# Where raw expert weights land before they are split, how far GpSimd runs behind ScalarE, and the order of the routing steps

## The chip, the cores and the metric

The kernel runs on one core of one Trainium2 chip. The metric is the device time of one execution in microseconds, the median of several runs. The engines are TensorE (PE; its weight loads are PEld), VectorE (DVE), ScalarE (ACT), GpSimd (POOL) and SyncE (SP), which only issues DMAs here. ACT and POOL issue some DMAs too, each from its own queue.

## What is computed

Two layers, each of a cross attention and a feed-forward network, on x of 16 blocks of 128 rows by 256 columns, with a context of the same shape. The change touches the first layer only:

```python
x = x + L0_xattn(layernorm(x), ctx, ctx, Wh, wg, wo, gamma, beta)
    # Q,K,V = x,ctx,ctx @ Wh (2 heads of 128); scores summed over the 16 blocks, times a decay mask
    # A = max(|sum|, 1); O = A @ V; Y = norm(O)*gamma+beta; out = (relu(x@wg) * Y) @ wo
x = x + L0_ffn(layernorm(x), ...)
    # router: 8 experts, the best 2 of each row, softmax weights over the two
    # expert: silu(x@w_gate) * (x@w_up) @ w_down, 176 hidden columns each
    # plus a shared expert of 352 hidden columns times sigmoid(x@shgate)
x = x + L1_xattn(...)     # softmax attention, layer norm over a block, projection
x = x + L1_ffn(...)       # weights and activations rounded to few levels
```

## The kernel before

`first_layers` and `last_layers` each hand every engine one program, written out by hand. The helper `steps(eng, count, stages)` (L48) unrolls a software pipeline: for each iteration it calls each stage function with its lag, in the order of the list; all ordering between engines is by semaphores. A block is numbered 2t+u.

**Stage A** (L395, L458, L667, L735, L850). For each block SP fetches x and the transposed context (`load_x`, `load_ctxT`), DVE and POOL normalise (`norm_rstd` on POOL is L126), PE transposes (L819), multiplies the context by Wh (L826), forms r (L833) and w (L839), and adds the block's scores into two banks (`s_score`, L847), which needs r copied from its bank by ACT (`s_r`, L708). Beside it, the weights of the expert layer are split for exact products: each float32 weight into a high part (float32r) and the rest. There are 40 steps: UPSTEPS = 20 steps of 352 columns for gate and up, and DOWNSTEPS = 20 steps of 88 rows by 256 columns for down. ACT makes the high part (`split_high`, L725), POOL the low part (`split_low`, L657). The raw data of the 20 up steps go through `w_raw`, two slots; ACT itself issues each fetch (`load_w`, L711) at the end of its iteration and waits for it at the start of the next:

```python
steps(act, NB, [(1, s_whi), (1, s_v), (1, s_r), (0, s_hT), (0, load_up)])
```

and `load_w` waits until POOL has finished with the slot. Of the down rows 16 steps are fetched by SP into `d_early`, which lies where `h2_hi` will lie, the last 4 into `w_raw`. The context has two slots; a new one is fetched when the scores of the block two before are done. POOL's order is `[(0, s_rstd), (1, s_wlo)]`.

**Stage B** starts after the scores of all blocks are made into `attT` by DVE (L464 to L468): O (`s_o`, L876), its norm, Y, product, transpose (L870), times wo (L863), x updated, the next norm (L131), transpose (L856), high and low parts of the normalised block (`h2_hi` by ACT at L742, `h2_lo` by DVE at L489), router logits (L892). All 20 down steps are split here (`s_whi2`, `s_wlo2`), and `s_h2hi` waits for `wlo_done`, since it writes over `d_early`. PE does one product without use in each iteration (`s_busy`, L898), 256 columns wide, and in the eight last ones too. After its last down fetch (L390) SP writes zeros into the DRAM array `pairs` (L401), fetches the small tables of the later layers, and once `weighted` and `experts_known` are set the context again (L415).

**The expert layer** has UNITS = 71 units: 32 for the shared expert (two for each block), then 39 tiles of routed rows. Each is `up` (L913), SiLU on ACT (L764), the product on DVE (`weigh`, L562), `turn_act` (L923), high and low part (ACT L771, DVE `act_low` L567), `down` (L931). DVE does the routing between: `route_first` ahead of unit 0 compares the logits of all pairs of experts, reduces them to ranks and makes the mask; PE counts with it (`count`, L935, after the up product of unit 1); `route_weights` stands in iteration 3 and `route_places` in iteration 4, which ends with the tile's experts and the weights. With `then` each of these instructions waits for the one before it. POOL scatters the rows into `pairs` (L688) when `placed` is set and the zeros are in; SP fetches tiles from it (L420) for `turn_gathered` (L956). ACT's tanh for the weights stands in iteration 4 and waits for step WEIGHED = 10 of the routing.

Of the kernel before, what the change touches and what calls it, by code (L numbers as in the profile page):

```python
# [29 lines left out]
DOWNEARLY = NB  # L30
# [3 lines left out]
XG, YG = 3, 3  # L34
AHEAD = 3
WTOTAL = 15
WEIGHED = 10
# [121 lines left out]
def first_layers(nc, a, core, bank, x, ident, half, late):  # L159
# [14 lines left out]
    w_raw = beside_w(2 * WSTEP).rearrange("p (u n) -> p u n", u=2)  # L174
    ctxT = beside_w(2 * D).rearrange("p (u h s) -> p u h s", u=2, h=HEADS)
# [4 lines left out]
    wu_hi = sb("wu_hi", [P, WUP], F32R, s2)  # L180
    wu_lo = sb("wu_lo", [P, WUP], F32R, s2)
    wd_hi = sb("wd_hi", [UH, 2 * NU, D], F32R, s2)
    wd_lo = sb("wd_lo", [UH, 2 * NU, D], F32R, s2)
    s4 = ExitStack()
    d_early = sb("d_early", [P, DOWNEARLY, D], F32, s4)
    wb = sb("wb", [P, NB, D], F32, s4)
    s4.close()
    h2_hi = sb("h2_hi", [P, NB, DC, P], F32R, s2)
    h2_lo = sb("h2_lo", [P, NB, DC, P], F32R, s2)
    wabs = sb("wabs", [P, 3], F32, s2)  # L190
    wtotal = sb("wtotal", [P, 3], F32, s2)
    thr = sb("thr", [P, 2, 3], F32, s2)
# [60 lines left out]
    ctxT_in = sem2("ctxT_in")  # L253
    wraw_in = sem2("wraw_in")
# [80 lines left out]
    def raw(n):  # L335

        if UPSTEPS <= n < UPSTEPS + DOWNEARLY:
            return d_early[0:UH, n - UPSTEPS]
        return w_raw[:, n % 2, :] if n < UPSTEPS else w_raw[0:UH, n % 2, 0:D]
# [27 lines left out]
    def _(sp):  # L367
# [8 lines left out]
        def load_ctxT(t, u):  # L376
            sp.wait_ge(ctxT_in[u], 16 * t)
            sp.wait_ge(scored[u], t)
            sp.dma_start(ctxT[:, u], a["ctxT"].rearrange("p (t u) h s -> p t u h s", u=2)[:, bass.ds(t, 1), u].rearrange("p o h s -> p (o h) s")).then_inc(ctxT_in[u], 16)

        def load_down(k):
            n = UPSTEPS + k
            if k == DOWNEARLY:
                sp.wait_ge(wlo_done, UPSTEPS)
            elif k >= DOWNEARLY + 2:
                sp.wait_ge(wlo_done, n - 1)
# [9 lines left out]
        for k in range(DOWNEARLY, DOWNSTEPS):  # L396
            load_down(k)
# [39 lines left out]
    def _(dve):  # L437
# [74 lines left out]
        def route_first():  # L512
# [10 lines left out]
            then(op)  # L523
            then(dve.tensor_reduce(rank, above, AX.X, ALU.add))
            dve.tensor_scalar(mask[:, 0:NB], rank, 2.0, None, ALU.is_lt).then_inc(mask_done, 1)
            dve.wait_ge(tanh_done, 1)
# [11 lines left out]
        def route_places():  # L538
# [10 lines left out]
            dve.tensor_copy(place[:], mine).then_inc(placed, 1)  # L549
# [67 lines left out]
        for i in range(UNITS + 2):  # L617
# [7 lines left out]
            if i in (3, 4):  # L625
                (route_weights if i == 3 else route_places)()
# [13 lines left out]
    def _(pool):  # L640
# [18 lines left out]
        def s_wlo(t, u):  # L659
            for n in split_steps(2 * t + u, UPSTEPS):  # L660
                split_low(n)
# [918 lines left out]
```

## Time and profile before

| | us |
|---|---|
| median of 3 runs (lowest, highest) | 473.11 (471.47, 474.51) |
| the profiled execution, its own time | 473.67 |
| its span, first to last instruction | 471.6 |
| mean granted TensorE clock, share of full speed | 0.948 |
| busy in the span: PE, DVE, ACT, POOL | 389.8, 311.4, 250.4, 211.6 |

The rows that the prediction rests on have a section of their own below, in groups. In a line of the timeline the first number is the start in microseconds from the span's start, the second the duration from the first to the last end of the instructions it merges; in brackets is the idle time of the engine just before, and what ended it. PE's instructions overlap, so their starts and not their durations give its pace. "late_w" and "kept" are memory that several tiles share: `w_raw`, `ctxT`, `r` and `w` lie in `late_w`, and `v` and the routing's tiles in `kept`.

### The profile page before, as it was taken

How to read it: one execution, taken by the hardware profiler on the slowest of the kernel's cores; microseconds unless marked ns; L12 is line 12 of the kernel's file. 1: busy time of each engine (PE TensorE's matmuls, PEld its weight loads, DVE VectorE, ACT ScalarE, POOL GpSimd, SP SyncE). 2: the span in 40 equal slices, each digit the busy share in tenths (PEclk: the TensorE clock that was granted, in tenths of full speed). 3: DMA queues.
4: the chain of work that ended last, by engine and by line, in shares of the span. 5: the costliest groups of instructions: out<-in, count | busy, mean ns of one | idle time of the engine just before them, and what ended most of it. 6: DMA issues, size and time to landing. Idle time of an engine off the chain costs nothing. (4 is left out here: it accounts for less than half of the span.)

```text
span 471.6 us, 9001 instructions
## 1 busy us (share of the span) xinstructions
PE 389.8 (83%) x2463; PEld 329.2 (70%) x2471; DVE 311.4 (66%) x941; ACT 250.4 (53%) x638; POOL 211.6 (45%) x322
## 2 busy tenths in 40 slices
PE   2877768999888999979999995079889937899893
PEld 2676647898787999979999994047767723555552
DVE  2544436997765444557689752357898757999983
ACT  1343334554322333445555553058888935999993
POOL 4444436998106774000000002587883366676730
PEclk9998998999988999999999997579999988999999
DMA  6555530001957333382343422222120000001001
GB/s 188 151 151 153 152 112 5 1 2 51 287 156 247 115 112 100 111 292 91 114 122 114 123 92 70 72 79 74 55 61 8 1 1 0 25 33 35 24 33 35
DMA packets 41034, 43.04 MB, mean 91 GB/s; under 512 B 4619, under 2 KB 38267, under 8 KB 40603
## 3 DMA queue, kind: packets, MB, share of 16 engines
q1 hardware_dynamic: 34346, 26.65, 18.7%
q0 software_dynamic: 3328, 9.06, 5.9%
q10 hardware_dynamic: 3312, 6.75, 4.6%
q8 instruction: 23, 0.38, 0.3%
q14 instruction: 25, 0.20, 0.1%
HBM read 25.93 MB, written 16.52 MB: 90 GB/s over the span
## 5 line engine op out<-in xcount | busy, mean ns | idle before, releaser
L1252 POOL DMA_INDIRECT gathered<-routed,place x32 | 32.9, 1029 | 116.3 <-POOLq L86 108.3
L764 ACT ACTIVATE silu_g<-bank 128x176 f32<-128x176 f32 x71 | 22.5, 318 | 66.0 <-PE bank L913 66.0
L562 DVE TENSOR_TENSOR act_f<-silu_g,bank 128x176 f32<-128x176 f32 x71 | 23.8, 336 | 42.4 <-ACT silu_g L764 42.0
L913 PE MATMUL bank<-wu_hi,h_hi 128*128 (+1 forms) x142 | 51.1, 360 | 0.6 <-DVE h_lo L578 0.6
L913 PE MATMUL bank<-wu_lo,h_hi 128*128 (+1 forms) x142 | 46.9, 331 | 0.0
L931 PE MATMUL bank<-wd_hi,act_hi 88*128 (+1 forms) x142 | 46.7, 329 | 0.2 <-ACT yg L784 0.2
L913 PE MATMUL bank<-wu_hi,h_lo 128*128 (+1 forms) x142 | 46.8, 330 | 0.0
L688 POOL DMA_INDIRECT pairs<-late_w,place x32 | 30.9, 966 | 30.1 <-DVE place L549 20.6
L931 PE MATMUL bank<-wd_lo,act_hi 88*128 (+1 forms) x142 | 40.4, 284 | 0.0
L931 PE MATMUL bank<-wd_hi,act_lo 88*128 (+1 forms) x142 | 40.3, 284 | 0.0
L657 POOL TENSOR_TENSOR wu_lo<-late_w,wu_hi 128x352 fp32r<-128x352 f32 x20 | 18.5, 929 | 32.8 <-ACT wu_hi L725 32.8
L567 DVE TENSOR_TENSOR act_lo<-bank,act_hi 88x256 fp32r<-88x256 f32 x71 | 29.8, 419 | 2.6 <-ACT act_hi L771 2.1
L1470 PE MATMUL bank<-late_w,xqT 128*128 128x512 bf16 x120 | 29.7, 387 | 2.1 <-ACT xqT L1378 1.7
L771 ACT ACTIVATE act_hi<-bank 88x256 fp32r<-88x256 f32 x71 | 27.1, 382 | 5.9 <-PE bank L923 5.1
L923 PE MATMUL bank<-ident,act_f 128*88 128x128 f32 x142 | 27.8, 278 | 2.3 <-DVE act_f L562 2.3
L913 PEld LDWEIGHTS bank<-wu_hi,h_hi 128*128 128x128 f32 x142 | 27.4, 193 | 2.2 <-issue 1.0
L931 PEld LDWEIGHTS bank<-wd_hi,act_hi 88*128 88x128 f32 x142 | 27.6, 194 | 0.9 <-issue 0.7
L931 PEld LDWEIGHTS bank<-wd_lo,act_hi 88*128 88x128 f32 x142 | 27.8, 196 | 0.0
L913 PEld LDWEIGHTS bank<-wu_lo,h_hi 128*128 128x128 f32 x142 | 27.6, 195 | 0.1
L913 PEld LDWEIGHTS bank<-wu_hi,h_lo 128*128 128x128 f32 x142 | 27.5, 194 | 0.0
L931 PEld LDWEIGHTS bank<-wd_hi,act_lo 88*128 88x128 f32 x142 | 27.4, 193 | 0.0
L1409 PE MATMUL bank<-h_late,gphiw 128*128 128x256 f32 x32 | 11.9, 455 | 18.8 <-DVE h_late L131 18.6
(208 smaller groups left out, 1160.4 us busy)
## 6 DMA issues: line engine op xcount, KB each, us to landing
pairs<-xg SPq DMA_DIRECT2D x3, 1664.0 KB, 13.6
xg<-pairs SPq DMA_DIRECT2D x39, 128.0 KB, 2.2
routed<-yg SPq DMA_DIRECT2D x39, 128.0 KB, 1.7
late_w<-in_wpack ACTq DMA_DIRECT2D x20, 176.0 KB, 2.4
x<-in_x SPq DMA_DIRECT2D x16, 128.0 KB, 2.2
late_w<-in_ctxT SPq DMA_DIRECT2D x16, 128.0 KB, 2.2
kept<-in_ctx SPq DMA_DIRECT2D x1, 2048.0 KB, 9.8
out<-x SPq DMA_DIRECT2D x16, 128.0 KB, 1.7
```

What stands on the lines that cost most here:

```text
L562: dve.tensor_tensor(act_f[:, u], silu_g[:, u], psU[u][:, HE:2 * HE], ALU.mult).then_inc(act_done, 1)
L567: dve.tensor_tensor(act_lo[:, u], psA[u][0:UH, 0:2 * P].rearrange("p (k n) -> p k n", k=2), act_hi[:, u].bitcast(F32), ALU.subtract).then_ ...
L657: pool.tensor_tensor(low(n), raw(n), high(n).bitcast(F32), ALU.subtract).then_inc(wlo_done, 1)
L688: pool.indirect_dma_start(out=pairs, out_offset=bass.IndirectOffsetOnAxis(ap=place[:, k, b:b + 1], axis=0), in_=w[:, b], in_offset=None).t ...
L764: act.activation(silu_g[:, u], psU[u][:, 0:HE], ACT.Silu).then_inc(silu_done, 1)
L771: act.activation(act_hi[:, u], psA[u][0:UH, 0:2 * P].rearrange("p (k n) -> p k n", k=2), ACT.Copy).then_inc(acthi_done, 1)
L913: mm = pe.matmul(psU[u][:, 0:2 * HE], xt[:, c], gate_up(wt, c, e), start=(n == 0), stop=(n == 5))
L923: mm = pe.transpose(psA[u][0:UH, k * P:(k + 1) * P], act_f[:, u, k * UH:(k + 1) * UH], ident[:])
L931: mm = pe.matmul(ps[:, 0:D], at[:, u, k], down_rows(wt, e, k), start=(first and n == 0), stop=(last and n == 5))
L1252: pool.indirect_dma_start(out=gathered[:, b, k], out_offset=None, in_=routed, in_offset=bass.IndirectOffsetOnAxis(ap=place[:, k, b:b + 1], ...
L1409: pe.matmul(psProj[:, 0:D], gphiw[:], h[:, u], start=True, stop=True).then_inc(proj_done[u], 1)
L1470: mm = pe.matmul(ps[k][:, :], xqT[:, u, c], wq[:, i, c * INNER + k * 512:c * INNER + (k + 1) * 512], start=(c == 0), stop=(c == DC - 1))
```

## The change

- `w_raw`, `d_early` and their waits go. `wu_raw` and `wd_raw` take the addresses of `wu_lo` and `wd_lo`; POOL writes each low part over the raw data it reads. ACT fetches the up weights in four blocks of 1,760 columns (880 KB), in iterations 0, 2, 4 and 6; no fetch waits for a slot.
- ACT splits with lag 2, at the end of its iteration, POOL with lag 3. In stage A 28 steps are split in place of 20 (DOWNEARLY = 8 of down), in stage B 12 in place of 20.
- The context has four slots. SP's 20 down fetches wait only for the fetch two before; `s_h2hi` doesn't wait for `wlo_done`.
- `s_busy` is 128 columns wide.
- A SiLU on two columns (`warm_first`) stands ahead of ACT's first tanh of the routing.
- The routing stands in pieces: ranks and mask in iteration 0, places in 1, the shared weights in 2, the tiles' experts in 4, the weights in 5, their last step in 8; ACT's tanh in 6, with WEIGHED = 22.

```diff
...
-DOWNEARLY = NB
+UPBLOCKS, DOWNEARLY = 4, 8
-XG, YG = 3, 3
+XG, YG, CT = 3, 3, 4
-WEIGHED = 10
+WEIGHED = 22
...
-    w_raw = beside_w(2 * WSTEP).rearrange("p (u n) -> p u n", u=2)
-    ctxT = beside_w(2 * D).rearrange("p (u h s) -> p u h s", u=2, h=HEADS)
+    ctxT = beside_w(CT * D).rearrange("p (u h s) -> p u h s", u=CT, h=HEADS)
+    wd_hi = sb("wd_hi", [UH, 2 * NU, D], F32R, s2)
+    s6 = ExitStack()
+    wu_raw = sb("wu_raw", [P, WUP], F32, s6)
+    wd_raw = sb("wd_raw", [UH, 2 * NU, D], F32, s6)
+    s6.close()
-    wd_hi = sb("wd_hi", [UH, 2 * NU, D], F32R, s2)
+    h2_hi = sb("h2_hi", [P, NB, DC, P], F32R, s2)
-    d_early = sb("d_early", [P, DOWNEARLY, D], F32, s4)
-    h2_hi = sb("h2_hi", [P, NB, DC, P], F32R, s2)
+    warm_first = sb("warm_first", [P, 2], F32, s2)
...
-    ctxT_in = sem2("ctxT_in")
-    wraw_in = sem2("wraw_in")
+    ctxT_in = [sem(f"ctxT_in{k}") for k in range(CT)]
+    up_in = [sem(f"up_in{k}") for k in range(UPBLOCKS)]
...
     def raw(n):
-        if UPSTEPS <= n < UPSTEPS + DOWNEARLY:
-            return d_early[0:UH, n - UPSTEPS]
-        return w_raw[:, n % 2, :] if n < UPSTEPS else w_raw[0:UH, n % 2, 0:D]
+        return wu_raw[:, n * WSTEP:(n + 1) * WSTEP] if n < UPSTEPS else wd_raw[:, n - UPSTEPS]
     def high(n):
...
         def load_ctxT(t, u):
-            sp.wait_ge(ctxT_in[u], 16 * t)
-            sp.wait_ge(scored[u], t)
-            sp.dma_start(ctxT[:, u], a["ctxT"].rearrange("p (t u) h s -> p t u h s", u=2)[:, bass.ds(t, 1), u].rearrange("p o h s -> p (o h) s")).then_inc(ctxT_in[u], 16)
+            b = 2 * t + u
+            if b >= CT:
+                sp.wait_ge(ctxT_in[b % CT], 16 * (b // CT))
+                sp.wait_ge(scored[u], t - CT // 2 + 1)
+            sp.dma_start(ctxT[:, b % CT], a["ctxT"][:, b]).then_inc(ctxT_in[b % CT], 16)
         def load_down(k):
-            if k == DOWNEARLY:
-                sp.wait_ge(wlo_done, UPSTEPS)
-            elif k >= DOWNEARLY + 2:
-                sp.wait_ge(wlo_done, n - 1)
...
         steps(sp, NB, [(0, load_x), (2, load_ctxT), (4, load_down_early)])
-        for k in range(DOWNEARLY, DOWNSTEPS):
+        for k in range(NB, DOWNSTEPS):
...
+        def route_ranks():
+        def shared_weights():
...
-            dve.tensor_copy(place[:], mine).then_inc(placed, 1)
+            then(dve.tensor_copy(place[:], mine))
+            dve.sem_inc(placed, 1)
+        def route_tiles():
+        def finish_weights():
...
-            if i in (3, 4):
-                (route_weights if i == 3 else route_places)()
+            if i == 0:
+                route_ranks()
+            if i == 1:
+                route_places()
+            if i == 2:
+                shared_weights()
+            if i == 4:
+                route_tiles()
+            if i == 5:
+                route_weights()
+            if i == 8:
+                finish_weights()
...
         def s_wlo(t, u):
-            for n in split_steps(2 * t + u, UPSTEPS):
+            for n in split_steps(2 * t + u, UPSTEPS + DOWNEARLY):
         def s_wlo2(t, u):
-            for n in split_steps(2 * t + u, DOWNSTEPS):
-                split_low(UPSTEPS + n)
-        steps(pool, NB, [(0, s_rstd), (1, s_wlo)])
+            for n in split_steps(2 * t + u, DOWNSTEPS - DOWNEARLY):
+                split_low(UPSTEPS + DOWNEARLY + n)
+        steps(pool, NB, [(0, s_rstd), (3, s_wlo)])
...
-        def load_w(n):
-            if n >= 2:
-                act.wait_ge(wlo_done, n - 1)
-            act.dma_start(w_raw[:, n % 2], a["wpack"][:, n * WSTEP:(n + 1) * WSTEP]).then_inc(wraw_in[n % 2], 16)
         def load_up(t, u):
-            for n in split_steps(2 * t + u, UPSTEPS):
-                load_w(n)
+            k = (2 * t + u) // 2
+            if u == 0 and k < UPBLOCKS:
+                n = WUP // UPBLOCKS
+                act.dma_start(wu_raw[:, k * n:(k + 1) * n], a["wpack"][:, k * n:(k + 1) * n]).then_inc(up_in[k], 16)
         def split_high(n):
-                act.wait_ge(wraw_in[n % 2], 16 * (n // 2 + 1))
+                act.wait_ge(up_in[n * UPBLOCKS // UPSTEPS], 16)
         def s_whi(t, u):
-            for n in split_steps(2 * t + u, UPSTEPS):
+            for n in split_steps(2 * t + u, UPSTEPS + DOWNEARLY):
         def s_whi2(t, u):
-            for n in split_steps(2 * t + u, DOWNSTEPS):
-                split_high(UPSTEPS + n)
-        steps(act, NB, [(1, s_whi), (1, s_v), (1, s_r), (0, s_hT), (0, load_up)])
+            for n in split_steps(2 * t + u, DOWNSTEPS - DOWNEARLY):
+                split_high(UPSTEPS + DOWNEARLY + n)
+        steps(act, NB, [(1, s_v), (1, s_r), (0, s_hT), (0, load_up), (2, s_whi)])
         def s_h2hi(t, u):
-            act.wait_ge(wlo_done, UPSTEPS + 2 * t + u + 1)
         def s_prodT(t, u):
...
         steps(act, NB, [(7, s_h2hi), (1, s_scale), (2, s_prodT), (1, s_whi2)])
+        act.activation(warm_first[:], half[:], ACT.Silu)
...
-            if i == 4:
+            if i == 6:
...
         def s_v(t, u):
-            pe.wait_ge(ctxT_in[u], 16 * (t + 1))
+            b = 2 * t + u
+            pe.wait_ge(ctxT_in[b % CT], 16 * (b // CT + 1))
-                mm = pe.matmul(psV[:, k * P:(k + 1) * P], ctxT[:, u, k], wh[:, k], start=True, stop=True)
+                mm = pe.matmul(psV[:, k * P:(k + 1) * P], ctxT[:, b % CT, k], wh[:, k], start=True, stop=True)
         def s_r(t, u):
...
-                mm = pe.matmul(psS[k][:, 0:P], ctxT[:, u, k], r[:, u, k], start=first, stop=last, skip_group_check=True)
+                mm = pe.matmul(psS[k][:, 0:P], ctxT[:, (2 * t + u) % CT, k], r[:, u, k], start=first, stop=last, skip_group_check=True)
         steps(pe, NB, [(0, s_T), (1, s_score), (0, s_v), (0, s_r), (0, s_w)])
...
         def s_busy(t, u):
-            pe.matmul(psN[:, 0:D], attT[:, 0], attT[:].rearrange("p h s -> p (h s)"), start=True, stop=True)
+            pe.matmul(psN[:, 0:P], attT[:, 0], attT[:, 1], start=True, stop=True)
         def s_busy_drain(t, u):
```

## Rows read from the trace of the kernel before

**Rows 1.** Stretches: us, PE, PEld, DVE, ACT, POOL busy, PEclk, DMA share, GB/s.
```profile
10.00:69.00 59.00, 45.29 (x288) 39.09 (x286) 25.89 (x89) 23.72 (x69) 26.15 (x36) 0.97 0.50 147
127.00:150.00 23.00, 18.48 (x120) 17.29 (x119) 15.14 (x56) 6.54 (x18) 5.42 (x6) 0.85 0.64 183
150.00:190.00 40.00, 40.00 (x298) 39.16 (x297) 18.67 (x52) 12.61 (x42) 25.47 (x27) 1.00 0.37 130
```

**Rows 2.** Waits from 10 to 65 us: total, times, longest.
```profile
POOL wu_lo L657 <- ACT wu_hi L725: 30.0, 17, 3.4
ACT wu_hi L725 <- DMA late_w<-in_wpack: 29.0, 17, 2.9
...
PE bank L847 <- ACT late_w L708: 11.1, 11, 2.5
```

**Rows 3.** Timeline of PE in stage A: four of the score products.
```profile
14.10 0.71 PE L847 MATMUL bank<-late_w 128*128 128x128 f32 x4 [0.53 <-ACT late_w L708]
...
24.68 0.71 PE L847 MATMUL bank<-late_w 128*128 128x128 f32 x4 [1.65 <-ACT late_w L708]
27.22 0.71 PE L847 MATMUL bank<-late_w 128*128 128x128 f32 x4
...
68.47 0.71 PE L847 MATMUL bank<-late_w 128*128 128x128 f32 x4 [2.22 <-ACT late_w L708]
```

**Rows 4.** Groups of instructions by line, 13 to 65 us: busy, mean ns, idle before.
```profile
L657 POOL TENSOR_TENSOR wu_lo<-late_w,wu_hi 128x352 fp32r<-128x352 f32 x18 | 16.7, 929 | 30.0 <-ACT wu_hi L725 30.0
...
L725 ACT ACTIVATE wu_hi<-late_w 128x352 fp32r<-128x352 f32 x18 | 8.9, 497 | 29.2 <-DMA late_w<-in_wpack 29.0
...
L126 POOL TENSOR_TENSOR ln_rstd<-ln_ve,half 128x1 f32<-128x1 f32 x14 | 7.7, 550 | 0.0
```

**Rows 5.** DMA issues of the page and of 196 to 203 us: KB, us to landing.
```profile
late_w<-in_ctxT SPq DMA_DIRECT2D x16, 128.0 KB, 2.2
...
xg<-pairs SPq DMA_DIRECT2D x3, 128.0 KB, 5.9
```

**Rows 6.** Timeline of PE: the first product of stage B.
```profile
70.89 1.19 PE L876 MATMUL bank<-kept,attT 128*128 128x128 f32 x4 [1.70 <-DVE attT L468]
```

**Rows 7.** Line L131 from 71 to 126 us: ns min/median/max, first and last start.
```profile
L131 DVE TENSOR_SCALAR late_w<-x,ln_mv,ln_rstd x16: 403/404/1287, 84.8 to 123.0; 128x256 f32<-128x256 f32 x16
```

**Rows 8.** Timeline of DVE in stage B: first and last of eight norms.
```profile
86.78 0.42 DVE L113 BATCH_NORM_STATS2 gn_stats<-bank 128x6 f32<-128x256 f32 x1
...
105.89 0.42 DVE L113 BATCH_NORM_STATS2 gn_stats<-bank 128x6 f32<-128x256 f32 x1
```

**Rows 9.** Timeline of PE in stage B.
```profile
103.40 0.59 PE L898 MATMUL bank<-attT 128*128 128x256 f32 x2
...
103.83 0.38 PE L856 MATMUL bank<-ident,late_w 128*128 128x128 f32 x2
...
115.32 1.03 PE L863 MATMUL bank<-wo,prodT 128*128 128x256 f32 x4
...
119.10 1.11 PE L863 MATMUL bank<-wo,prodT 128*128 128x256 f32 x4
```

**Rows 10.** Timeline of PE in the expert layer: units 2, 5, 8 and the first gathered tile.
```profile
131.81 0.41 PE L913 MATMUL bank<-wu_hi,h_hi 128*128 128x352 f32 x1
...
144.57 0.42 PE L923 MATMUL bank<-ident,act_f 128*88 128x128 f32 x2 [2.32 <-DVE act_f L562]
...
149.21 0.33 PE L913 MATMUL bank<-wu_hi,h_hi 128*128 128x352 f32 x1
...
192.75 0.38 PE L956 MATMUL bank<-ident,xg 128*128 128x128 f32 x2
```

**Rows 11.** Timeline of DVE: first and last step of the places.
```profile
140.16 0.15 DVE L540 TENSOR_SCALAR kept<-bank 128x8 f32<-128x8 f32 x1
...
142.58 0.18 DVE L549 CAST place<-kept 128x32 uint32<-128x32 f32 x1
```

**Rows 12.** Timeline of SP's queue: the first tiles fetched after the scatter.
```profile
184.87 1.28 SPq L420 DMA_DIRECT2D xg<-pairs  x3
```

## The prediction

> **What bounds the kernel now.** I read the busy time by stretches first, then the waits of each stretch, the timeline around the longest of them, and the groups by line for the price of one instruction. In stage A PE is busy 45.3 of 59 us, every other engine under 27 [rows 1]: it is a chain. The waits name it: ACT waits 29.0 us in 17 times for the raw weights, POOL 30.0 us for ACT's high part, and PE 11.1 us for the copy of r [rows 2]. The fetch is issued at the end of ACT's iteration and waited for at the start of the next, so its time to landing stands in ACT's loop, and the copy of r, which PE's score product needs, stands behind it. The score products start at 14.10 and 68.47 us, 15 cycles of 3.62 us on average. Where nothing waits, two of them are 2.54 us apart (24.68 to 27.22) [rows 3].
>
> In stage B the eight norms show a DVE cycle of (105.89 - 86.78) / 7 = 2.73 us [rows 8], about what PE does. Near its end comes a stretch of 3.78 us between two products that are a cycle apart (115.32 to 119.10) [rows 9]: there ACT waits for the last raw down rows, whose slot POOL had to free.
>
> In the expert layer a unit takes (192.75 - 149.21) / 23 = 1.89 us [rows 10], with PE busy without a gap at clock 1.00; in the 23 us before it, the clock was 0.85 and PE idle 4.5 us [rows 1]. Unit 2 starts at 131.81 and unit 8 at 149.21: 17.4 us for six units that cost 11.3. The long stall, 2.32 us, ends with DVE's product of a unit, which stood behind the routing's places [rows 10, 11].
>
> **Stage A.** Removed are the fetches' landing from ACT's loop and the wait for a slot. What is late next? PE itself at 2.54 us, unless an engine has more work than that for a block. Splits are 28 in 16 blocks, 1.75 each. ACT: 1.75 x 0.50 for them plus three copies, which I price at 0.39 each, estimated between the 0.50 of a split with 352 columns and nothing: 2.0 us. POOL: 0.55 for the norm plus 1.75 x 0.93 = 2.18 us, and 2.41 in a block with two up splits [rows 4]. Both fit, POOL narrowly. POOL's lag of 3 behind ACT's 2 leaves it no wait. Then 15 cycles cost 38.1 us in place of 54.4: 16.3 us less.
>
> Added waits: ACT waits once for each of four blocks of 880 KB. Behind the first wait, in iteration 2, stand the copies of v and r, and PE's score product behind them. It is issued some two cycles earlier. I charge 0.8 us for the start. SP's fetch of a context now waits for the scores of four blocks back, not two; its 2.2 us to landing [rows 5] has three cycles of cover. Between the ends: nothing is gained if another engine takes ACT's place at once; PE's whole idle time in the stretch is 59 - 45.3 = 13.7 us [rows 1], though part of its busy time is at a clock below full (0.97), and by the score products it is 16.3. I take 16.3 - 0.8 = 15.5, with 10 to 17 for the range, nearest to the measured cycle because a cycle without waits did occur.
>
> At the end of A, POOL still has some five splits, those of its last three iterations. Stage B's first norm on POOL comes after DVE's mask work and PE's first product, 2.4 us after the last scores start (68.47 to 70.89) [rows 3, 6] and more, so they lie beside it; without that cover they would cost what a split costs, 0.93 each at most.
>
> **Stage B.** (1) Eight of 20 down splits leave, on ACT and POOL; with 0.72 estimated for a down split from the 0.93 of 352 columns (256/352, plus a fixed part), POOL has 5.8 us less in 16 blocks. Where two splits came in one block DVE's cycle grew. (2) The useless product takes 0.43 us between its start and the next transpose (103.40 to 103.83) [rows 9]; half of it is 0.21. In the full cycles DVE at 2.73 stands behind PE, so only about 0.1 of it counts; in the drain of eight iterations more of it. (3) The wait for the last raw rows goes: 3.78 - 2.73 = 1.05 us, and more, as the drain's cycle is shorter; I take 1.5. Full cycles give 16 x 0.1 = 1.6, the drain about 1.2. The sum is 4.3. The bounds: 1.0 if only the stall goes, 6.5 if all of 24 x 0.21 = 5.0 counts with 1.5. The waits taken from the high parts' copy cost nothing now, as they were met long before.
>
> DMAs that move: SP no longer waits for splits, so the zeros of 4.9 MB and the small tables start at the beginning of stage B. Nothing else is fetched there but the last down rows, which are ahead of them in the queue.
>
> **Start of the expert layer.** The ranks now stand behind unit 0's product on DVE, so the mask comes some 0.3 us later; PE waits for it as before, and the table load of SiLU, now ahead of the routing, lies in that wait and earns nothing. The places take 142.58 + 0.18 - 140.16 = 2.6 us [rows 11] and now stand in iteration 1, behind PE's count. PE has by then the up product of unit 2, a transpose, down of unit 0, and up of unit 3 to do, over 3 us, so the 2.32 us stall goes, and with it the second stretch at a lower clock. ACT's tanh waits in iteration 6 for the weights of iteration 5; behind it stands the SiLU of unit 7, which PE's stock of one unit covers. The first stretch at the lower clock stays, since the idle time ahead of it stays. Of the 6.1 us over the six units' cost I leave 2.2 and take 3.9. The bounds are 0 (a stall moved, not removed) and 6.1.
>
> The places come earlier, so the scatter ends earlier. That earns nothing: SP fetches the first tiles at 184.87 [rows 12] and PE takes one at 192.75 [rows 10].
>
> **The sum.** The profiled execution took 473.67 us, 2.07 more than its span, and 0.56 more than the median of the runs. 473.67 - 15.5 - 4.3 - 3.9 = 449.97; I say 450.0 for the median too. The likeliest case's own range is 446 to 454.
>
> **Rules of the skill weighed.** While 1 MB transfers from ACT's queue were landing, SP's transfers of 128 KB took 5.9 us, against 2.2 for the same size in stage A [rows 5]. The Trainium skill, page "DMA: Bandwidth & Descriptors", section "Queues, rings and completion order", says that each DMA engine takes turns between queue rows a packet at a time, so that a row with large packets holds up the other. The trace agrees, with 5.9 us; by this rule alone the sum would be that of the first rival. In stage B one of 16 DVE instructions of L131 took 1.287 us and the median 0.404 [rows 7]. The Trainium skill, page "SBUF — State Buffer", section "SBUF: two separate sides", says that DVE and GpSimd share a port pair under an exclusive lock, so that the loser waits for the whole instruction. The maximum agrees, the median says that it is rare; by the rule each stage A cycle would gain up to one split's rest.
>
> **Rivals.**
> 1. The four blocks hold up SP's fetches. For: 5.9 against 2.2 us [rows 5]. Against: x runs several blocks ahead and the context has four slots. Uncovered, four times 3.7 us come back: 14.8. With half covered 7.4: 457.4.
> 2. DVE and POOL hinder each other where the cycle is near full: the stage's cycle becomes 3.0 us in place of 2.54, 15 x 0.46 = 6.9 us: 456.9. For: POOL at 2.18 to 2.41 of 2.54; against: the median of rows 7.
> 3. The routing's pieces stall PE as one lump did, with the lower clock behind: 3.9 come back, 453.9. Against: over 3 us of PE work stand beside the places.
> 4. Slower than before: a split on POOL stretches as L131 did, by 1.287 / 0.404 = 3.2, to 2.97 us. Then POOL needs 0.55 + 1.75 x 2.97 = 5.7 us a block, 2.1 over today's 3.62, so stage A is 15 x 2.1 = 32 us longer, and with the other terms' 8.2 the time is 497. It decides slower from a cycle of 3.62 + 8.2 / 15 = 4.17 us, which is a split of 2.07 us. Against: the 18 splits measured have a mean of 0.929 beside a busy DVE [rows 4].
>
> **How the numbers follow.** The forecast has 0.62, rival 1 0.16, rival 2 0.10, rival 3 0.08, rival 4 0.03, and 0.01 is left for a loss too small to place. The range 444 to 459 takes in rivals 1 to 3 in their middle and, below, stage A at 17 with stage B at 6.5 and the start at 6.1, not all of it. A measurement of this kernel can tell about 1% from no change. Faster by over 1% holds all of the first four cases: 0.96; within 1% 0.01; slower 0.03.
>
> **What would show it.** The score products 2.5 to 2.6 us apart and the last near 52 us; no wait of ACT for raw weights but one short one; stage B's first product near 54 us; no stall of ACT on raw rows near the drain's end; no PE idle over 1 us between units 2 and 8, and one low-clock stretch in place of two; unit 31's first gathered tile about 24 us earlier than 192.75, and everything behind it unchanged in length. The prediction is wrong if SP's x or context fetches appear among PE's or DVE's waits (rival 1), if POOL's splits are over 1 us or the norm's factor on POOL is what DVE waits for (2, 4), or if PE waits for DVE's product in units 2 to 8 (3).

## The result and the profile after

The changed kernel takes 450.28 us (448.68 to 452.89, four runs) against 473.09 for the kernel before beside it (four runs): ratio 0.9515, interval [0.9472, 0.9557]. The forecast was 450.0. The profiled execution took 452.89 us with a span of 450.6, so it is its slowest run; before, it was 473.67 and 471.6. The sum of the stages below is therefore read within the two spans, 21.0 us apart. Medians are over all runs, while the ratios, each to the kernel before run beside it, leave out runs in a slower state, over 1.5% above the fastest of their kernel.

The start of PE's first product of each stage gives the split (worked out from the rows here and of before; the last column is that of the prediction):

| stage | before | after | gained | forecast |
|---|---|---|---|---|
| start to stage B's first product | 70.9 | 54.1 | 16.8 | 15.5 |
| stage B to the first up product | 55.8 | 51.7 | 4.1 | 4.3 |
| first up product to the first gathered tile | 66.1 | 61.8 | 4.3 | 3.9 |
| from there to the last down product | 95.2 | 97.4 | -2.2 | 0 |
| the rest of the span | 183.6 | 185.6 | -2.0 | 0 |

No line of the change is in the last row's code. In all profiles, those of the experiments below included, it lies between 183.3 and 185.6: the three of the kernel before's kind at 183.3 to 183.6, nine of eleven of the changed kind at 184.6 to 185.6, the other two at 183.3 and 183.6. The clock parts them: in the five at 183.3 to 183.6 it is at 1.2 GHz for 32 us of this stretch, in the other nine for 35 to 41. No experiment was about it, and what sets the clock there stays open. With this row the profiled run is 2.9 us over the forecast, and the median run, which has no profile, is not.

The same code does not take the same time in each profile either. Five of the changed kind have the changed kernel's stage A as it is; there the score products take 37.0 to 39.9 us from first to last, and stage B's first product starts at 52.4 to 55.6. So a difference of a us or two between two profiles says little by itself.

**Stage A.** The stretches of the changed kernel (columns as in [rows 1]): stage A, the start of the expert layer.
```profile
10.00:54.00 44.00, 41.56 (x286) 37.30 (x286) 32.92 (x92) 27.27 (x77) 31.58 (x42) 1.00 0.72 225
106.00:129.00 23.00, 20.56 (x150) 19.33 (x150) 16.86 (x62) 6.43 (x22) 10.76 (x11) 0.93 0.32 109
```
The reader is to see PE at 41.56 of 44 us where it had 45.29 of 59 [rows 1], and 225 GB/s in place of 147. The waits of 10 to 54 us, against [rows 2]:
```profile
ACT hT L717 <- PE bank L834: 14.2, 16, 2.2
...
POOL wu_lo L675 <- ACT wu_hi L740: 4.0, 7, 1.5
...
PEld bank L834 <- DVE h L131: 2.0, 8, 0.3
```
ACT's 29.0 us of waiting for raw weights are gone, POOL's 30.0 are 4.0, and ACT now waits for PE: the engines have changed places. The timeline of PE, against [rows 3] and [rows 6]:
```profile
14.25 0.61 PE L863 MATMUL bank<-late_w 128*128 128x128 f32 x4
16.67 0.61 PE L863 MATMUL bank<-late_w 128*128 128x128 f32 x4
19.09 0.61 PE L863 MATMUL bank<-late_w 128*128 128x128 f32 x4
21.55 0.61 PE L863 MATMUL bank<-late_w 128*128 128x128 f32 x4
...
51.27 0.61 PE L863 MATMUL bank<-late_w 128*128 128x128 f32 x4
54.07 0.68 PE L892 MATMUL bank<-kept,attT 128*128 128x128 f32 x4 [2.19 <-DVE attT L467]
```
These score products are 2.42 to 2.46 us apart and all fifteen cycles 2.47 on average, under the 2.54 taken as the floor. The groups of L675 and L131 show the one thing that went as a rival said, in small: POOL's split kept its duration, against [rows 4], and DVE's normalization lost its own (ns min/median/max).
```profile
L675 POOL TENSOR_TENSOR wu_lo<-wu_raw,wu_hi x20: 927/936/1090, 17.8 to 45.2; 128x352 fp32r<-128x352 f32 x20
...
L131 DVE TENSOR_SCALAR h<-x,ln_mv,ln_rstd x15: 397/968/1182, 10.1 to 47.5; 128x256 f32<-128x256 f32 x15
```
In the kernel before, the same line in the same stage had 399/413/416. The timelines of DVE and POOL show when:
```profile
20.08 1.14 DVE L131 TENSOR_SCALAR h<-x,ln_mv,ln_rstd 128x256 f32<-128x256 f32 x1
```
```profile
20.14 1.87 POOL L675 TENSOR_TENSOR wu_lo<-wu_raw,wu_hi 128x352 fp32r<-128x352 f32 x2 [0.79 <-ACT wu_hi L740]
```
DVE's instruction and POOL's two splits start 0.06 us apart, and DVE's ends 0.15 us after the first split. That is so all ten times that DVE's takes over 0.6 us: the split beside it started between 0.44 us before and 0.10 us after it, and DVE's ends 0.15 us behind that split. Three times the split started 0.09 to 0.19 us after DVE's; then DVE's kept its 0.40 us and the split took 1.00 to 1.09, as here:
```profile
40.21 0.40 DVE L131 TENSOR_SCALAR h<-x,ln_mv,ln_rstd 128x256 f32<-128x256 f32 x1
```
```profile
40.31 1.98 POOL L675 TENSOR_TENSOR wu_lo<-wu_raw,wu_hi 128x352 fp32r<-128x352 f32 x2 [0.47 <-ACT wu_hi L740]
```
The Trainium skill, page "SBUF — State Buffer", section "SBUF: two separate sides", speaks of an exclusive lock on a shared port pair; the trace agrees, with 0.968 us against 0.413 as the median, and with the 1.00 to 1.09 us of the split where it was the later one. What PE pays is its weight load's wait for h, 2.0 us in 8 times.

**Stage B.** Two norms on DVE, the ninth and the last of the 16, against [rows 8]:
```profile
71.67 0.42 DVE L113 BATCH_NORM_STATS2 gn_stats<-bank 128x6 f32<-128x256 f32 x1
...
90.73 0.42 DVE L113 BATCH_NORM_STATS2 gn_stats<-bank 128x6 f32<-128x256 f32 x1
```
(90.73 - 71.67) / 7 is 2.72 us, as before: this cycle gained nothing. Before, the 16 norms stood between 72.12 and 108.87 us, 36.75 apart; now from 54.79, 35.94 apart. From the last norm to the first up product it was 17.8 us and is 15.0. So the drain gave 2.8, the norms 0.8, and 0.5 lies ahead of the first norm. The 0.8 are held down by the clock, at 1.2 GHz from 55.2 to 62.0 us: in six other profiles of the changed kind, with a full clock there, the 16 norms are 34.6 us apart. What they gained is in the odd cycles: the kernel before has one of 3.28 us (83.50 to 86.78) and one of 2.98, the changed kernel none over 2.73.

**Start of the expert layer.** The timeline of PE, against [rows 10]: units 0 and 2, the two waits, unit 8, the first gathered tile.
```profile
105.74 0.41 PE L929 MATMUL bank<-wu_hi,h_hi 128*128 128x352 f32 x1
...
110.37 0.22 PE L955 MATMUL bank<-mask,earlier 128*128 128x136 bf16 x1 [1.30 <-DVE mask L526]
111.14 0.41 PE L929 MATMUL bank<-wu_hi,h_hi 128*128 128x352 f32 x1
...
115.38 0.42 PE L939 MATMUL bank<-ident,act_f 128*88 128x128 f32 x2 [1.14 <-DVE act_f L570]
...
124.17 0.33 PE L929 MATMUL bank<-wu_hi,h_hi 128*128 128x352 f32 x1
...
167.57 0.38 PE L972 MATMUL bank<-ident,xg 128*128 128x128 f32 x2
```
And DVE's first and last step of the places, with the product behind them, against [rows 11]:
```profile
112.18 0.15 DVE L543 TENSOR_SCALAR kept<-bank 128x8 f32<-128x8 f32 x1
...
114.59 0.18 DVE L552 CAST place<-kept 128x32 uint32<-128x32 f32 x1
114.99 0.34 DVE L570 TENSOR_TENSOR act_f<-silu_g,bank 128x176 f32<-128x176 f32 x1 [0.21 <-DVE place L552]
```
Units 2 to 8 take 13.03 us, against 17.4; the two units ahead of them took 5.2 us and take 5.4. The stall didn't go; 1.14 us of 2.32 is left, at its old cause.

**The gathered tiles.** The late weights are fetched by ACT at the same unit in both kernels (by 1 MB each). First their stretch in the changed kernel, with the clock, then that of the kernel before:
```profile
182.00:192.00 10.00, 6.36 (x30) 5.64 (x29) 4.92 (x8) 2.74 (x8) 0.00 (x0) 0.66 0.31 105
```
```profile
206.00:216.00 10.00, 7.59 (x44) 6.97 (x43) 5.58 (x9) 3.54 (x12) 0.00 (x0) 0.83 0.45 155
```
DVE, whose line L591 adds up absolute values of the first late weight, waits for the last of the three to land (4.51 us after the change; the second line is the kernel before, 2.60); on PE a gathered tile comes late:
```profile
185.19 1.75 DVE L591 TENSOR_REDUCE wabs_part<-late_w 128x3 f32<-128x1536 f32 x1 [4.51 <-DMA late_w<-in_qdown]
```
```profile
208.52 1.75 DVE L583 TENSOR_REDUCE wabs_part<-late_w 128x3 f32<-128x1536 f32 x1 [2.60 <-DMA late_w<-in_qdown]
```
```profile
185.58 0.69 PE L972 MATMUL bank<-ident,xg 128*128 128x128 f32 x2 [2.50 <-DMA xg<-pairs]
```
The 2.2 us that this stage gives back are in these rows: the wait on DVE is 1.9 longer, and the lower clock, from 185.0 to 191.8 us, is twice as long as in the kernel before. But nothing shows that the change brought them. Eight other profiles have this stage's code as it is, with the changes of stage A and B or most of them; there it takes 93.9 to 96.9 us, with a median of 94.8, and the same wait is 2.17 to 4.58 us, as the third late weight takes 7.5 to 9.8 us to land. In one of them, of a kernel that differs by a table load alone:
```profile
181.34 1.75 DVE L591 TENSOR_REDUCE wabs_part<-late_w 128x3 f32<-128x1536 f32 x1 [2.29 <-DMA late_w<-in_qdown]
```
In the kernel before the stage took 95.2 us, and 94.5 in its kind's one other profile. So the 2.2 lie in what this stage differs between executions.

### The profile page after: what moved, and what is told of

The parts are those of the page before. It is cut to its first block and busy times, and to the rows that moved or that the text cites. A ratio compares the mean times of both kernels' runs of the same rounds, so it can differ in the third digit from the quotient of the medians.

```text
span 450.6 us, 8972 instructions
## 1 busy us (share of the span) xinstructions
PE 385.1 (85%) x2471; PEld 326.5 (72%) x2471; DVE 316.1 (70%) x941; ACT 251.7 (56%) x639; POOL 212.3 (47%) x322
## 5 line engine op out<-in xcount | busy, mean ns | idle before, releaser
L706 POOL DMA_INDIRECT pairs<-late_w,place x32 | 30.9, 967 | 22.6 <-DVEq L553 13.2
L1486 PE MATMUL bank<-late_w,xqT 128*128 128x512 bf16 x128 | 32.7, 398 | 1.3 <-ACT xqT L1394 1.3
L1231 DVE TENSOR_TENSOR gu<-bank,silu 128x512 f32<-128x512 f32 x32 | 20.6, 685 | 6.1 <-PE bank L1486 5.6
```

Of the source, the lines that this page charges most:

```text
L706: pool.indirect_dma_start(out=pairs, out_offset=bass.IndirectOffsetOnAxis(ap=place[:, k, b:b + 1], axis=0), in_=w[:, b], in_offset=None).t ...
L1231: dve.tensor_tensor(gu[:, u, k * 512:(k + 1) * 512], psUp[k][:, :], silu2[:, u, k * 512:(k + 1) * 512], ALU.mult).then_inc(gu_done[u], 1)
L1486: mm = pe.matmul(ps[k][:, :], xqT[:, u, c], wq[:, i, c * INNER + k * 512:c * INNER + (k + 1) * 512], start=(c == 0), stop=(c == DC - 1))
```

## The experiments

Each edit is of the changed kernel unless it says otherwise. A stage is read from one profile, the whole from the runs. Stage A is given from the first matmul of the score products to the last, 37.4 us in the changed kernel. The experiments ran in three groups, each on one chip with the kernel before beside it: 479.4 us beside the experiments on fetches, lags, the size of a fetch and the pieces alone, 474.4 beside the early splits, the table load and the last two, 475.0 beside the others.

**Two context slots.**
```
-XG, YG, CT = 3, 3, 4
+XG, YG, CT = 3, 3, 2
```


> The changed kernel with two context slots in place of four; all else stays. Theory (the landing in ScalarE's loop was what stage A paid for): the slot of a block is fetched when the scores of two blocks back are done, and PE has 2.5 us of other work until it needs it, against 2.2 us to land and 0.35 to issue; while a block of 880 KB lands it takes up to 5.5. So some 4 to 6 us are lost in stage A: 455 us, stage A's score products about 41 us from first to last in place of 37. Rival (the context's slots carried the gain): stage A goes back to more than half of its old length, 463 us or more.

457.46 us (456.26 to 459.13), ratio 0.9644 [0.9587, 0.9701]. The score products take 47.4 us from first to last, not 37.4. Waits of 14 to 60 us:
```profile
PEld bank L842 <- DMA late_w<-in_ctxT: 8.5, 4, 2.7
PE bank L842 <- DMA late_w<-in_ctxT: 7.7, 4, 2.5
```
With two slots the context's landing stands in PE's loop. The slots carry 7.2 us of the gain by the medians. That is between the two expectations: the median is nearer to the theory's 455, but stage A lost 10.0 us, more than half of what it had gained, which is what the rival said. The clock was low for 3.4 us of it in this profile.

**One fetch a step, waited for an iteration later** (all else as changed: place, four slots; ACT's and POOL's lags as before).
```
-steps(pool, NB, [(0, s_rstd), (3, s_wlo)])
+steps(pool, NB, [(0, s_rstd), (1, s_wlo)])
-steps(act, NB, [(1, s_v), (1, s_r), (0, s_hT), (0, load_up), (2, s_whi)])
+steps(act, NB, [(1, s_whi), (1, s_v), (1, s_r), (0, s_hT), (0, load_up)])
-            k = (2 * t + u) // 2
...
+            for n in split_steps(2 * t + u, UPSTEPS + DOWNEARLY):
+                if n < UPSTEPS:
+                    act.dma_start(raw(n), a["wpack"][:, n * WSTEP:(n + 1) * WSTEP]).then_inc(up_in[n], 16)
```


> The changed kernel, raw data still in place of the low halves and four context slots, but each up step fetched by itself at the end of ScalarE's iteration and waited for at the start of the next, and GpSimd at lag 1, as before; no slot is waited for, and 28 steps are still split in stage A. Theory (the landing in ScalarE's loop was the price): landing and 0.35 us of issue each stand in the loop again, the cycle of the score products goes back to 3.2 to 3.5 us for the blocks that fetch, twelve of 16: about 8 to 10 us more, 459 us. Rival (the slots, which GpSimd had to free, were the price): 450 to 452.

464.33 us (463.86 to 465.97), 14.5 more than the kernel of the next experiment but one, which ran on the same chip and is as fast as the changed one. Its waits of 15 to 60 us:
```profile
POOL wu_lo L675 <- ACT wu_hi L739: 23.2, 13, 4.4
ACT wu_hi L739 <- DMA wu_raw<-in_wpack: 20.8, 13, 2.4
```
The waits of [rows 2] are back although no slot has to be freed, and the score products take 52.1 us, against 54.8 before. So it was the landing in ACT's loop, with the order and the lags that go with it, and not the two slots of the raw weights: the time is 5 us over the theory's 459, and further from the rival's. The clock was low for 6.8 us of the stage.

**Only the lags and the order undone** (the four block fetches kept): the first two pairs of lines of the last edit.

> The changed kernel with its four fetches of 880 KB but the old places of the splits: ScalarE's at lag 1 ahead of its copies of v and r, GpSimd's at lag 1. Theory: the data are there after the first block, so only the first wait costs, some 4 us, and the splits ahead of the copy of r 0.5 to 1 us in each of some blocks: 455 us. Rival (the order of ScalarE's iteration and GpSimd's lag carry the gain): 460 or more.

456.16 us (454.77 to 457.6), 6.3 over the same neighbour. The score products begin at 16.82 in place of 14.25, and the first three cycles take 11.8 us in place of 7.3: ACT waits for the first blocks at the head of its iteration (5.1 us the longest). From the fifth cycle on they are 2.2 to 2.6 apart. The theory's 455 holds. The order and the lags protect the start, and of the 14.5 above 8.2 are the fetch of each step. In this profile the clock was at 0.50 from 16.2 to 23.0 us, in the same cycles, and the trace does not part the two; the medians do not hang on it.

**Only the size of a fetch** (20 of 176 KB, one or two an iteration; the lags kept): the last part of that edit.

> The changed kernel with lags 2 and 3 kept, but 20 fetches of 176 KB in place of four of 880 KB, each in the iteration two ahead of its split. Theory: the size of a fetch carries nothing, each has two cycles to land: 450.3 us, within 1.5. Rival (the large rows load the weights faster or hold up the other queue): 3 us or more to either side; the issues cost ScalarE 0.33 us each, 16 more of them 5.3 us of its time, beside PE's work.

449.88 us (447.5 to 450.22), against 450.28 with blocks, as the theory had it: the size carries nothing that the whole time shows. The two were not run side by side, and by the ratio, 0.9405 [0.931, 0.9499], it would be an estimated 5 us better than the blocks; the last experiment, where small fetches are no better, speaks against that. In the profile the score products take 39.1 us, with cycles of up to 2.92, so in stage A small fetches cost rather than earn.

**The routing in one lump**, as before: ranks and the shared weights ahead of unit 0, the weights in iteration 3, places, tiles and the last weights in iteration 4.
```
-            if i == 1:
-                route_places()
...
+            if i == 3:
+                route_weights()
             if i == 4:
+                route_places()
                 route_tiles()
+                finish_weights()
```


> The changed kernel with the routing back in lumps: ranks, mask and shared weights ahead of unit 0, weights in iteration 3, places, tiles and last step in iteration 4, the tanh in 4. Theory: the stall of 2.3 us at unit 5 and the low clock behind it come back, 4.1 us as between the two traces: 454.4 us, with 17.4 us from unit 2 to unit 8. Rival (the pieces only moved the stall and the later stages take the rest back): within 1 us of the changed kernel, 449.5 to 451.5.

452.14 us (449.59 to 453.81), 0.9552 [0.9496, 0.9608]. It is in neither range, 0.6 above the rival's and 2.3 under the theory, and its interval overlaps the changed kernel's. Units 2 to 8 take 14.51 us against 13.03: that is the pieces' worth at a full clock, 1.5 us. PE and the stretches, of this kernel:
```profile
121.45 0.42 PE L935 MATMUL bank<-ident,act_f 128*88 128x128 f32 x2 [2.57 <-DVE act_f L570]
```
```profile
103.00:110.00 7.00, 6.61 (x39) 6.02 (x39) 5.45 (x23) 2.01 (x5) 0.00 (x0) 0.51 0.00 0
110.00:126.00 16.00, 13.43 (x97) 12.65 (x96) 10.58 (x36) 4.58 (x16) 5.02 (x5) 1.00 0.25 73
```
The stall is back with 2.57 us, and the clock stays at 1.00 behind it. So the stall by itself does not bring the low clock. In that kernel it stood at 132 to 136 us, after the wait for the mask, and at 146 to 149 us:
```profile
132.00:136.00 4.00, 4.00 (x20) 3.88 (x19) 1.18 (x3) 1.08 (x3) 0.00 (x0) 0.57 0.77 202
...
146.00:149.00 3.00, 3.00 (x14) 2.88 (x14) 0.76 (x2) 0.70 (x2) 2.39 (x3) 0.50 0.96 311
```

**Only the pieces, in the kernel before** (its routing in the pieces of the change).

> The kernel before with nothing but the routing in pieces (the tanh in iteration 6). By the lump put back into the changed kernel, which cost 1.9 us: 471.5 us. By the prediction's price of 3.9 us for that part: 469.4 us. If the stretches of low clock at units 2 and 7 hang on the routing's order, they go here too and the time is 468.5; if they don't, only the stall shrinks, from 2.3 to about 1.1 us, and two such stretches stay.

474.67 us (466.18 to 477.49), ratio 0.9832 [0.966, 1.0003]: too wide to tell. Its four runs lie 11 us apart, and the trace is of one of the two longest. It shows the stall of units 2 to 8 at 1.13 us, as in the changed kernel, where the kernel before has 2.32. It takes 13.04 us for these units, at a clock of 1.00, and 61.9 from the first up product to the first gathered tile, where the kernel before had 66.1. So in this profile the whole of the stage's gain is there with the pieces alone; but its low clock fell ahead of unit 2, from 121.6 to 138.6 us, and one trace does not say that the pieces kept it there.

**The filling product at 256 columns.**
```
-            pe.matmul(psN[:, 0:P], attT[:, 0], attT[:, 1], start=True, stop=True)
+            pe.matmul(psN[:, 0:D], attT[:, 0], attT[:].rearrange("p h s -> p (h s)"), start=True, stop=True)
```


> The changed kernel with the product without use at 256 columns again. Theory of the prediction: 0.21 us in each of 24 iterations, of which about 2.8 us count: 453.1 us. Rival: the narrower product left PE less busy in the drain, so the clock was low in the first units (106.4 to 108.9 us in the trace after), and the wider one gives back there what it costs: within 0.8 us of the changed kernel.

451.08 us (449.45 to 452.54), 0.951 [0.9449, 0.9571]: within 0.8, the rival's range, but its reason is not seen. In its profile the drain is 1.4 us longer, 16.4 against 15.0. The 16 norms are 34.7 us apart, 1.2 less than in the changed kernel, because there is no low clock at stage B's beginning in that run; against the 34.6 of the profiles without one, 256 columns cost nothing there. The clock is low for 3.4 us in the first units here too, from 113.0 us.

**All down splits in stage B.**
```
-UPBLOCKS, DOWNEARLY = 4, 8
+UPBLOCKS, DOWNEARLY = 4, 0
```


> The changed kernel with no down split in stage A: all 20 run in stage B, on ACT and POOL, from raw rows that stand in place. Theory: the gain of stage B (55.8 to 51.6 us from its first product to the first up product) is mostly the eight splits that left it, since half of the filling product earned under 1 us; then stage B takes 54 to 55 us, stage A's score products keep their 37.4 us or lose up to 1, and the time is 452 to 453.5. Rival: the gain was the wait for the last raw rows, which stays away here: stage B within 0.8 us of 51.6, time 449.5 to 451.

452.63 us (450.47 to 453.88), 0.9562 [0.95, 0.9624]. Stage B takes 53.0 us against 51.7. The time is in the theory's range, the stage between the theory's 54 and the rival's. The 16 norms are 36.5 us apart, with one cycle of 3.29 as in the kernel before, against 34.6 to 36.1 in the others of the changed kind. The eight splits are worth about 1.3 by this stage and 2.4 by the medians; the interval is too wide to set it against the rival's 451.

**Without the early table load.**
```
-        act.activation(warm_first[:], half[:], ACT.Silu)
```


> The changed kernel without the SiLU that loads the table ahead of the routing (the table load then stands behind tanh's wait). Theory: that load lies in a wait for the mask and earns nothing, so 449.5 to 451. Rival: the load of 1.3 us stands between the mask and unit 0's gate, and PE waits for it: 451.3 or more, with the first up product's unit later by over 1 us.

449.91 us (446.26 to 452.35): it earns nothing, as forecast.

**The late weights fetched earlier.**
```
-            if 0 <= e < 3:
-                load_late(e, ("qgate", "qup", "qdown")[e])
+            if e in (-5, -3, -1):
+                load_late((e + 5) // 2, ("qgate", "qup", "qdown")[(e + 5) // 2])
```


> The changed kernel with ScalarE's three fetches of 1 MB for the last layer in iterations 5, 3 and 1 ahead of the first gathered tile, in place of tiles 0, 1 and 2. Theory (the 2.3 us given back after unit 8 are a stall at tile 4 to 6, where DVE waits 4.5 us for the last of the three and PE 2.5 us for a tile behind them in the DMA queues): PE idles no more there and the clock stays up, 5 us less: 445.5 us. Rival (the loss after unit 8 is scatter of a run): the time stays, 449.5 to 451.5; or the fetches now hold up the first tiles, and it is slower.

444.56 us (443.24 to 445.74), 0.9371 [0.9316, 0.9426], the best version. Of this kernel, the fetches' ten microseconds and DVE's first sum:
```profile
180.00:190.00 10.00, 10.00 (x73) 9.40 (x72) 8.43 (x16) 5.67 (x18) 0.00 (x0) 1.00 0.38 115
```
```profile
179.93 1.74 DVE L591 TENSOR_REDUCE wabs_part<-late_w 128x3 f32<-128x1536 f32 x1
```
DVE no longer waits, PE is busy without a gap, and the stage from the first gathered tile takes 91.2 us, in place of 97.4 and of a median of 94.8 in the other profiles.

**The same edit in the kernel before.**

> The kernel before, with only the three late weights fetched two, four and six units earlier than now. In the kernel before, the fetches' stretch (206 to 216 us) lost 2.4 us of PE, in the changed one (182 to 192) 3.6, beside a lower clock in both. Theory: the fetches cost the kernel before less than the changed one, where moving them gave 5.7: 2.5 to 4 us here, so a ratio of 0.9915 to 0.995. Rival: it is a cost of the fetches' place alone and equal in both: 5 to 6 us, ratio 0.987 to 0.9895.

470.08 us (468.71 to 476.41, ten runs), ratio 0.9926 [0.9887, 0.9965]: in the theory's range, though the interval reaches into the rival's. The stage takes 91.3 us here too, in place of 95.2. So with the fetches out of the way it is the same in both kernels, and they cost 3.9 us before. After the change they cost 6.2 in the profiled execution and 2.7 to 5.7 in the eight others: whether the change made them dearer is not shown.

**Early late weights and small fetches together.**

> The changed kernel with the late weights fetched earlier, and the raw up weights fetched in 20 pieces of 176 KB in place of four of 880 KB. Each by itself gave 444.6 and 449.9. Theory: the first counts, the second carries nothing: 443.5 to 445.5. Rival: the pieces, issued one an iteration, let x and contexts through sooner at the start: the score products begin and end 0.5 to 1 us earlier, 442.5 to 443.5.

445.77 us (444.86 to 448.43), 0.9414 [0.9365, 0.9463]: no better than the first alone, so the rival falls; it is 0.3 over what the theory gave. The score products take 39.3 us, as with the small fetches alone. Against these, 449.88, the early fetches earn 4.1.

## Why the prediction was right, and where its steps were not

**Stage A, 15.5 forecast, 16.8 measured.** The cause was right and is shown: the fetch of each step back in ACT's loop, with its order and lags, costs 14.5 us. The cover that the context's landing was to have holds with four slots and not with two, 7.2 us, so the slots are a part of this term and not a detail; the prediction had priced them only as a risk. The two prices do not add up to the term, as each stands for a wait that would hide the other. The size was short by 1.3, which is within what this stage differs between profiles; in this one the floor of 2.54 us, one measured gap of a waiting kernel, was too high, as the 15 cycles took 37.0 us, 2.47 each, in place of 54.4. The start charge of 0.8 isn't seen: the first score product moved by 0.15, thanks to the order, as the kernel without it shows.

**The port.** Against rival 2 the prediction set the median of [rows 7], which was of stage B and of a lag at which POOL's splits missed L131. With the new lag they meet, and the median is 0.968. That argument failed. The rival failed all the same, since DVE has room for it in the cycle: with all down splits in stage B it meets POOL less often (a median of 0.415), and the cycle is 2.46 us against 2.47. Rival 1 occurs only in small: PE's waits for a context came to 1.5 us in the whole stretch, and in the profile with the filling at 256 columns, whose stage A is the same, three of them stand in cycles of 2.90 to 3.71 us and the stage takes 39.9. Rival 4 did not occur: a split takes 0.936 in the median.

**Stage B, 4.3 forecast, 4.1 measured.** The total is right, and so is the drain: it was to give 1.2 + 1.5 = 2.7 and gave 2.8, of which the filling product's half is 1.4, by the profile with 256 columns. The full cycles failed. They were priced at 1.6 from the same half and gained nothing by it (2.72 against 2.73, and 34.7 us against 34.6 for the 16 norms). What the norms gained, 0.8 here and 2.1 in the profiles with a full clock, is for the most part the eight splits that left, as without them leaving it is 36.5 us; the prediction named them and gave them no term. The clock was lower here after the change (0.93 over 54 to 106 us, against 0.97 over 71 to 127), an estimated 2 us of PE's work by 52 x 0.07 less 56 x 0.03; so that the total came out as forecast has some luck in it.

**The start of the expert layer, 3.9 forecast, 4.3 measured, with the mechanism wrong in part.** The step that failed is "so the 2.32 us stall goes, and with it the second stretch at a lower clock". With the pieces half the stall stays. DVE takes up the places only after unit 0's low part, for which it had waited 1.37 us (they start at 112.18), so they end at 114.77, and PE, out of stock by 114.24, waits. That second stretch did go, but with the lump in the changed kernel the stall is there and the clock stays full, so the stall is not enough to bring it. The pieces earn 1.5 us in units 2 to 8 where both clocks are full, and 1.9 by the medians, which is not clear of the noise. The other 2.9 of the 4.4 in these units is the low clock: in the kernel before PE waited 2.20 us for the mask at full clock and then ran units 2 and 7 slow; in the changed kernel and in the one with the lump it is slow while it would wait for the mask anyway, and that wait is 1.30 and 0.39. The mask's row of the kernel before and of the one with the lump:
```profile
131.04 0.22 PE L939 MATMUL bank<-mask,earlier 128*128 128x136 bf16 x1 [2.20 <-DVE mask L525]
```
```profile
108.71 0.27 PE L951 MATMUL bank<-mask,earlier 128*128 128x136 bf16 x1 [0.39 <-DVE mask L526]
```
With the pieces it also matters less where it falls. In eleven profiles these units take 13.0 to 13.2 us, and in three of them the clock is low for some 3.4 us of it, where PE would have waited for DVE, and no such wait is left; with the lump they took 17.4 and 17.1 us with the low clock in them and 14.5 without. No experiment moved the low clock by itself, so what sets its place stays open. Rival 3, put at 0.08, had its sign, a wait of PE for DVE's product in units 2 to 8, but half as long as with the lump; its price of 3.9 did not come back.

**"Everything behind it unchanged in length".** In the profiled execution this misses by 4.2 us, 2.2 at the late weights' fetches and 2.0 in the rest, and by the other profiles it holds for the fetches' stage: 94.8 us in the median, against 95.2 and 94.5. For the rest it stays open. The profiled execution is 2.6 us over the median of its kernel's runs, so its two losses are in part its own; the 1.5 us that the stages ahead of them gained over the forecast stand against the rest of them. The median at 450.28 therefore has some luck in it.

## What to carry to other kernels

When a fetch is issued at the end of an iteration and waited for at the head of the next, its landing is in the loop: give it a place of its own, and then ask which other fetch (here the context) has just as little cover. A stall's neighbour in the trace is not its effect: before a stretch at a lower clock is added to a stall's price, look for a run in which the stall is there and the stretch isn't. After a large gain read the stages that the change doesn't touch as well; one of them held 4 to 6 us here. But read them in several profiles: a stage that seemed to give 2.2 us back was, in the median of eight others with the same code, as long as before.

## What the runs showed of the hardware

**The granted clock.** In all profiles it falls to 1.2 GHz from 2.4 in some stretches, in the changed kernel from 55.2 to 62.0, 106.4 to 109.8 and 185.0 to 191.8 us among others. What it costs depends on what PE would have done: 1.3 us in the first of these (16 norms in 35.9 us, against 34.6 at a full clock), an estimated 1.4 to 1.5 for each of the two in units 2 to 8 of the kernel before (17.4 against 14.5), and nothing where PE would have waited. The same code has them at different places from version to version, one or two in stage B or none.

**DVE beside POOL.** A DVE normalization of 128x256 went from a median of 0.413 to one of 0.968 us when POOL's splits started with it. Who pays is a matter of tenths of a us: DVE, up to 0.77 us, when the split starts up to 0.1 us after it or earlier, and POOL, 0.07 to 0.16, when it starts 0.1 to 0.2 after it.

**Large transfers on another queue.** With three 1 MB fetches on ACT's queue, one gathered tile of 128 KB took 5.5 us to land and a return of the same size 5.6, against 2.1 and 1.7 after them, as these rows of the DMA issues of the changed kernel show (181 to 182 us, and 182 to 192 us):
```profile
routed<-yg SPq DMA_DIRECT2D x1, 128.0 KB, 5.6
xg<-pairs SPq DMA_DIRECT2D x1, 128.0 KB, 5.5
```
```profile
routed<-yg SPq DMA_DIRECT2D x2, 128.0 KB, 1.7
xg<-pairs SPq DMA_DIRECT2D x1, 128.0 KB, 2.1
```
The fetch of the tile at 181.33 is the one before PE's 2.50 us of waiting that end at 185.58. The Trainium skill, page "DMA: Bandwidth & Descriptors", section "Queues, rings and completion order", has the engines take turns between rings by packets; the trace agrees, with 5.5 against 2.1 us, and so does the gain of 4.1 to 5.7 us from fetching the large ones sooner, while the tiles have cover. That the turns go by packets, and not by some other measure, no run here shows.
